# Moving buffer fills and a weight load of a four-layer transformer kernel into its first attention, and clearing its shared semaphores beside the next norm

## The chip, the cores and the metric

The kernel runs on one core of one Trainium2 chip. The metric is the device time in microseconds (us) of one execution. The kernel before was run three times: 2531.2, 2532.45 and 2537.93 us. A further execution was recorded by the profiler.

The engines are called as in the profile: PE (TensorE), with PEld for its weight loads, DVE (VectorE), ACT (ScalarE), POOL (GpSimd) and SP (SyncE, which here issues most of the DMAs and does nothing else). Each runs its own instruction stream and meets the others through semaphores.

## The reference, cut to what matters

```python
x = x + xattn0(layernorm(x), ctx)   # 16 heads of 64, with biases
x = x + moe0(layernorm(x))          # top-2 of 8 experts, a * sigmoid(b)
x = x + xattn1(layernorm(x), ctx)   # one head of 256, mask
x = x + ffn1(layernorm(x))          # ternary weights, gelu
x = x + xattn2(layernorm(x), ctx)   # 16 heads of 16, mask
x = x + moe2(layernorm(x))          # argmax of 8 experts, relu
x = x + xattn3(layernorm(x), ctx)   # 16 heads of 64, no bias
x = x + moe3(layernorm(x))          # shared expert plus top-2 of 8, silu
```

`x` has 2 x 512 tokens of 256 numbers, `ctx` 2 x 1024 tokens of 256; everything is float32. The keys and values of `xattn3` are `ctx @ Wk` and `ctx @ Wv`: they need nothing of `x`, so they can be computed at any earlier time.

## The kernel before, in words

**Stages and blocks.** `x` stays in on-chip memory as 8 tiles of 128 tokens. The eight sublayers run one after the other. Each consists of blocks (`nc.Block()`); a block holds one piece of program for each engine that takes part, and no engine starts the next block until all have ended this one. A sublayer with attention has two blocks: the norm (`layer_norm`, line 234) and the attention proper (line 324). A sublayer with experts has three: the norm, the routing (`route`, line 1173) and the experts (`routed_experts`, line 1583). The norms are counted here as the first to the eighth.

**A norm** (lines 251 to 321). SP issues the loads that the caller hands in. DVE takes the statistics (L269, L272), adds the epsilon (L274), waits for ACT's square root (L304), refines its inverse (L277 to L281), writes the normalised tiles `xn` (L283) and, where the attention has an output bias, adds it to `x` (L288). PE transposes `xn` 16 times into four PSUM banks (L319), which ACT (L307) and DVE (L292) copy to `xnT`. `xn` itself is not read again in a plain attention.

**The first norm** is handed `first_of_all` (line 368): SP issues the weights of the first group, then `first_loads` (line 209), which is the context `ctxT` in two halves (L212) and two fills of HBM buffers with zeros, `by_slot` and `result_by_slot`, 3 MB each (L216), and then the load of the keys' columns of the fourth attention's weights, `ahead_raw`, 1 MB in two DMAs (L1927).

**The first attention** (16 heads in 8 groups of two, two batches, so 16 phases: `first`, 14 of kind `mid` in a hardware loop, `last`). Within a phase PE computes scores (L629), DVE the negated row maxima (L938), ACT the exponentials (L811), PE transposes them (L670), ACT (L870) and DVE (L1088) copy these out of PSUM, and PE multiplies them with the values (L644). The projections of the next batch and the output product of the last one are put between these as fills, in the order of a table written by hand (`PAIR`). ACT takes the keys of a fill (L782, L803), POOL makes the low parts of queries and keys (L1136, L1139) and spreads the reciprocals of the row sums (L1121), which PE turns (L594) before DVE scales the output (L1022). The `last` phase has no projections. SP reloads the weights of the group after next once per two phases: L354 to L362 when the last value fill has been taken, L500 for the output weights.

**Products by parts.** A float32 product is made of three faster ones: a matrix is rounded to `fp32r` (the high part) and the rest subtracted (the low part). In the first attention ACT makes the high parts of `xnT` and `ctxT` (L875), DVE the low ones (L1094), POOL both of the weights (L1148, L1150).

**ContextAhead** (line 1902) computes keys and values of the fourth attention early, as 48 units: 32 of keys, then 16 of values. A unit is six matmuls of 512 columns into one of three PSUM banks (`project`, L1960), a copy by ACT into one of four stages (L1971), and a store to HBM that ACT issues (L1974, L1978); a stage is used again once its store has landed. The high parts of the weight are made by ACT (`high_parts`, L1934), the low ones by POOL (`low_parts`, L1940). The keys' parts are made in the second norm, the values' columns are loaded there into the same buffer once the keys' parts are ready (`load_values`), and the values' parts are made in the experts after unit 26. Units 0 to 6 run in the routing, 7 to 26 at the start of the experts, 27 to 47 at their end.

**The experts of the first layer.** SP issues the weights of two experts, the common down weights, waits until POOL's 16 scatters into `by_slot` have landed (L1627) and loads the sorted rows in three DMAs (L1640). PE runs units 7 to 26, then transposes the sorted rows (L1735), then works through the experts' tiles (L1750, L1758). At the end POOL gathers the results in 16 DMAs (L1719), DVE adds them to `x` (L1841), and PE and ACT run units 27 to 47. SP ends the block with a wait for the last stores (line 1706).

**Shared semaphores.** The stages use one set of semaphores, found by name (`shared`, line 134). After each of the eight sublayers `clear_shared` (line 141) opens a block of its own in which SP clears all that the sublayer used: 28 after each of the first three attentions, 28 after the first experts, 10 after the feed-forward, 27 after the second experts, 30 after the fourth attention and 42 at the end, ahead of the store of the output (L2028).

## Time and profile before

| | |
|---|---|
| three runs, us | 2531.2, 2532.45 (median), 2537.93 |
| the profiled execution, us | 2525.4 |
| its span in the trace, us | 2523.6 |
| busy in the span: PE, DVE, ACT, POOL | 83%, 51%, 39%, 13% |
| mean rate of the DMAs over the span | 49 GB/s |

The span is the time from the first to the last instruction recorded; the profiled execution's own time is 1.8 us more. Busy shares are means over stages that differ: the first attention keeps PE busy nearly all the time, the norms hardly use it. A row of the timeline gives the start, the busy time, the engine and line, the operation with its output and inputs, a count, and in brackets how long the engine was idle before it and what ended that. "PEq L143" as the releaser means that the engine was waiting for the barriers around the block of line 143.

### The profile page before, as it was taken

What the parts mean: (1) busy time and instruction counts of PE and PEld (TensorE: products, weight loads), DVE (VectorE), ACT (ScalarE), POOL (GpSimd) and SP (SyncE); (2) the same over time, 40 slices, a digit from 0 to 9 for tenths busy, and PEclk for the clock granted to TensorE, in tenths of its full rate; (3) what the DMA queues carried; (4) which work ended last, traced back from release to release, by engine and by line L of the source; (5) the groups of instructions that cost most, each with busy time, mean ns of one, the idle gap of its engine ahead of it and who ended that gap; (6) DMA issues with size and microseconds to landing.
All of it is one profiled execution on the core that took longest, in us unless ns stands there. A gap on an engine that the chain in (4) does not pass through costs nothing. (4 is left out here: it accounts for less than half of the span.)

```text
span 2523.6 us, 41164 instructions
## 1 busy us (share of the span) xinstructions
PE 2091.1 (83%) x14394; PEld 1588.8 (63%) x14395; DVE 1279.6 (51%) x2357; ACT 973.2 (39%) x1760; POOL 319.9 (13%) x360
## 2 busy tenths in 40 slices
PE   3999999997899696689998855389999994888964
PEld 2777777775787355455665534267677763788964
DVE  3566566664123445467777761366766664421111
ACT  2555455552333113255656521255555552110100
POOL 1111111111202000000100001211211112200002
PEclk9999999998899898789999977699999997899987
DMA  5000000002524300000000003201111101502231
GB/s 182 9 10 9 9 9 9 9 10 93 187 90 150 121 1 3 28 8 1 10 9 0 3 1 108 86 26 33 34 33 32 43 23 46 175 5 93 98 112 61
DMA packets 80739, 124.38 MB, mean 49 GB/s; under 512 B 10730, under 2 KB 61938, under 8 KB 77170
## 3 DMA queue, kind: packets, MB, share of 16 engines
q1 hardware_dynamic: 63768, 100.34, 12.1%
q10 hardware_dynamic: 13056, 12.59, 1.4%
q0 software_dynamic: 3840, 10.49, 1.3%
q8 instruction: 43, 0.70, 0.1%
q14 instruction: 32, 0.26, 0.0%
HBM read 91.27 MB, written 32.11 MB: 49 GB/s over the span
## 5 line engine op out<-in xcount | busy, mean ns | idle before, releaser
L670 PE MATMUL psum<-ident,L_prob 128*128 128x128 f32 x3136 | 423.0, 278 | 47.7 <-ACT L_probT L870 46.5
L670 PEld LDWEIGHTS psum<-ident,L_prob 128*128 128x128 f32 x3136 | 349.8, 142 | 161.7 <-ACT L_prob L811 78.6
L811 ACT ACTIVATE L_prob<-psum,L_negmax 128x1024 f32<-128x1024 f32 x256 | 285.4, 1115 | 335.4 <-DVE L_negmax L938 335.4
L1088 DVE COPY L_probT<-psum 128x512 f32<-128x512 f32 x392 | 270.7, 691 | 207.1 <-PE psum L670 206.6
L938 DVE TENSOR_REDUCE L_negmax<-psum 128x1 f32<-128x1024 f32 x256 | 301.6, 1220 | 121.7 <-PE psum L629 121.7
L644 PE MATMUL psum<-L_probT,L_V 128*64 128x256 f32 (+2 forms) x3200 | 349.5, 390 | 10.3 <-ACT L_probT L870 5.6
L629 PE MATMUL psum<-L_K,L_Q 64*128 64x512 f32 (+1 forms) x2048 | 295.5, 417 | 15.6 <-ACT L_prob L811 7.8
L644 PEld LDWEIGHTS psum<-L_probT,L_V 128*64 128x64 f32 (+2 forms) x3200 | 191.3, 131 | 149.6 <-issue 71.3
L870 ACT COPY L_probT<-psum 128x512 f32<-128x512 f32 x392 | 225.6, 576 | 138.2 <-PE psum L670 138.1
L629 PEld LDWEIGHTS psum<-L_K,L_Q 64*128 64x128 f32 (+1 forms) x2048 | 181.4, 188 | 77.8 <-issue 29.7
L811 ACT ACTIVATE L_prob<-L_prob,L_negmax 128x1024 f32<-128x1024 f32 x128 | 147.1, 1149 | 159.0 <-DVE L_negmax L958 157.1
L1750 PE MATMUL psum<-L3f_sortedT,L3f_up_sb 128*118 x1280 | 152.3, 283 | 33.4 <-DMA L3f_down_sb<-in_L3f_down 28.8
L954 DVE CUSTOM_DVE_ANT_0 L_prob<-psum,L_mbias 128x1024 f32<-128x1024 f32 x128 | 156.1, 1219 | 45.3 <-PE psum L629 45.3
L1750 PEld LDWEIGHTS psum<-L3f_sortedT,L3f_up_sb 128*118 128x118 f32 x1280 | 151.1, 191 | 36.1 <-issue 35.2
L1139 POOL TENSOR_TENSOR L_K<-L_k_raw,L_K 128x512 fp32r<-128x512 f32 x80 | 103.1, 1288 | 383.0 <-ACT L_K L803 382.8
L585 PE MATMUL psum<-L_wqkv,ctxT 128*128 128x128 f32 (+1 forms) x1088 | 142.4, 284 | 7.5 <-DVE L_V L999 3.9
L585 PEld LDWEIGHTS psum<-L_wqkv,ctxT 128*128 128x128 f32 x1088 | 131.1, 192 | 17.1 <-DVE L_V L999 5.5
L1121 POOL COPY L_rexp<-L_recip 128x256 f32<-128x256 f32 x84 | 34.3, 408 | 741.8 <-DVE L_recip L1015 732.8
L1784 ACT ACTIVATE L3f_gate<-psum 118x512 f32<-118x512 f32 x40 | 23.9, 597 | 223.3 <-PE psum L1750 223.3
L1813 DVE TENSOR_TENSOR L3f_hidden<-psum,L3f_gate 118x512 f32<-118x512 f32 x40 | 27.7, 692 | 158.6 <-PE psum L1750 158.6
L319 PE MATMUL psum<-ident,xn 128*128 128x128 f32 x128 | 34.5, 443 | 84.8 <-DVE xn L283 84.8
L1750 PE MATMUL psum<-L0f_sortedT,L0f_up_sb 128*128 x640 | 79.2, 285 | 10.7 <-issue 10.7
(333 smaller groups left out, 2679.0 us busy)
## 6 DMA issues: line engine op xcount, KB each, us to landing
L3f_up_sb<-in_L3f_up SPq DMA_DIRECT2D x8, 1888.0 KB
k_ahead<-ahead_stage ACTq DMA_DIRECT2D x32, 256.0 KB, 3.3
L0f_up_sb<-in_L0f_up SPq DMA_DIRECT2D x8, 1024.0 KB
L_k_raw<-k_ahead SPq DMA_DIRECT2D x16, 512.0 KB, 3.5
L3f_down_sb<-in_L3f_down SPq DMA_DIRECT2D x8, 944.0 KB
v_ahead<-ahead_stage ACTq DMA_DIRECT2D x16, 256.0 KB, 4.4
L_mraw<-in_L_mask SPq DMA_DIRECT2D x2, 2048.0 KB, 10.1
L_V<-v_ahead SPq DMA_DIRECT2D x16, 256.0 KB, 2.7
```

The costliest lines, as they stand in the source:

```text
L319: last = nc.tensor.transpose(bank[2 * k + h][:, j * P:(j + 1) * P], xn[:, 4 * h + j, k * P:(k + 1) * P], ident[:])
L585: last = nc.tensor.matmul(FB[:, i * cols:(i + 1) * cols], ctxT[:, kt, b * SK + t * P:b * SK + (t + 1) * P], wqkv[:, kt, 2 * cols:3 * cols] ...
L629: last = nc.tensor.matmul(S[two][n][:, :], Q[r, b, i, t * P:(t + 1) * P], K[r, b, j, n * N:(n + 1) * N], start=(m == 0), stop=(m == len(pr ...
L644: last = nc.tensor.matmul(o, V[:, b, kt, (h * rows if ncc == 1 else c * P): ((h + 1) * rows if ncc == 1 else (c + 1) * P)], probT[:, hf, h ...
L670: last = nc.tensor.transpose(TR[i][:, j * P:(j + 1) * P], prob[:, s % att.probs, kt * P:(kt + 1) * P], ident[:])
L811: nc.scalar.activation(prob[:, s % att.probs, :], src, ACT.Exp, bias=negmax[:, s:s + 1], accum_out=sums[:, s:s + 1]).then_inc(prob_ready, 1)
L870: nc.scalar.copy(probT[:, hf, h, 0:4, q * P:(q + 1) * P], TR[0][:, :].rearrange("p (k q) -> p k q", q=P)).then_inc(evac_act, 1)
L938: nc.vector.tensor_reduce(negmax[:, s:s + 1], SPAN[s % 2], AX_X, ALU.max, negate=True).then_inc(max_ready, 1)
L954: nc.vector.tensor_tensor_reduce(masked[:, s % att.probs, :], src, mb, 1.0, -3e38, ALU.add, ALU.max, top[:, s:s + 1]).then_inc(dve_chain, 1)
L1088: nc.vector.tensor_copy(probT[:, hf, h, 4:8, q * P:(q + 1) * P], TR[1][:, :].rearrange("p (k q) -> p k q", q=P)).then_inc(evac_dve, 1)
L1139: ins = nc.gpsimd.tensor_tensor(K[:, b, 1, cut], k_raw[:, cut], K[:, b, 0, cut], ALU.subtract)
L1750: last = nc.tensor.matmul(dst[m][:, t, :], up[:, c, hf * half + t, k, m, :], sortedT[:, k, bass.ds(g * P, P)], start=(k == 0), stop=(k == ...
```

## The change

1. The two fills of zeros leave `first_loads` and become `clear_slots`. SP issues them in the `first` phase of the first attention, after its weight loads. The load of the keys' columns follows them there, as four DMAs of 256 KB, into `xn` in place of a buffer of its own.
2. The high parts of the keys' columns are made by ACT in the `last` phase of the first attention, one after each of its first two pairs; the low parts by POOL in the same phase, between its two spreads.
3. In the second norm PE computes units 0 to 3 ahead of its transposes, and ACT takes units 0 and 1 ahead of its square root and 2 and 3 behind it. The routing runs units 4 to 10, the start of the experts 11 to 30, their end 31 to 47.
4. The values' columns are loaded in the experts, after the first weights and ahead of the wait for the scatters, as four DMAs. Their parts are made where they were.
5. There are two sets of shared semaphores, used in turn by the sublayers. The blocks that cleared them are gone; SP clears the set of the sublayer before in the next norm, after its loads. The last set is not cleared.

```diff
-        pool_of_sems, lately_used = {}, []
+        sets_of_sems, lately_used, retired, stage = ({}, {}), [], [], [0]
         def shared(name):
...
+            turn = stage[0] % 2
+            if name not in sets_of_sems[turn]:
+                sets_of_sems[turn][name] = sem(f"{name}{turn}")
+            lately_used.append(sets_of_sems[turn][name])
+            return sets_of_sems[turn][name]
-        def clear_shared():
-            with nc.Block() as block:
-                @block.sync
-                def _(sp):
-                    for s in lately_used:
-                        sp.sem_clear(s)
+        def end_stage():
+            retired.extend(lately_used)
             lately_used.clear()
+            stage[0] += 1
+        def clear_retired(sp):
+            for s in retired:
+                sp.sem_clear(s)
+            retired.clear()
...
+        def clear_slots(sp):
             sp.wait_ge(zeros_made, 1)
             for rows in (by_slot, result_by_slot):
...
                         if early:
                             early(sp)
-                        if kv:
-                            kv.load_values(sp)
-                    if kv:
-                        @block.gpsimd
-                        def _(pool):
-                            kv.low_parts(pool, 0)
+                        clear_retired(sp)
...
-                        if kv:
-                            kv.high_parts(act, 0)
                         act.wait_ge(ident_made, 3 + E)
                         nc.scalar.activation(sd_early[:], ones[:, 0:1], ACT.Sqrt)
+                        if kv:
+                            kv.take(act, 0, 2)
                         act.wait_ge(ln_var_ready, n + 1)
                         nc.scalar.activation(sd[:], ve[:], ACT.Sqrt).then_inc(ln_sd_ready, 1)
+                        if kv:
+                            kv.take(act, 2, 4)
...
                         if beside:
                             beside[1](pe)
+                        if kv:
+                            kv.project(pe, 0, 4)
...
                                 load_w(sp, g)
                                 sp.wait_ge(w_split, g + 1)
                                 load_wqk(sp, g + 1)
+                            if kv and kind == "first":
+                                clear_slots(sp)
+                                kv.load(sp, 0, xn)
...
                             takes_at(i, 2)
+                            if kv and kind == "last" and i < 2:
+                                kv.high_part(act, 0, i, xn)
...
                         if ph[0] != "first":
                             spread(count(ph, 2, 0))
+                        if kv and ph[0] == "last":
+                            kv.low_parts(pool, 0, xn)
...
                         sp.dma_start(down[:, 0], a[name + "_wo"]).then_inc(fixed_loaded, 16)
+                    if kv:
+                        kv.load(sp, 1, kv.raw)
                     sp.wait_ge(scattered, scattered_before + 16 * choices * TT)
...
-                kv.take(act, 7, 27)
-                kv.high_parts(act, 1)
+                kv.take(act, 11, 31)
+                for i in range(2):
+                    kv.high_part(act, 1, i, kv.raw)
...
-            def load(self, sp, m):
+            def load(self, sp, m, raw):
                 cut = slice((m + 1) * P, (m + 2) * P)
                 for kt in range(KT):
-                    sp.dma_start(self.raw[:, kt, :].rearrange("p (g c) -> p g c", c=P),
-                                 a["L3_wqkv"][0:8, :, kt, cut].rearrange("g p c -> p g c")).then_inc(self.loaded, 16)
+                    for i in range(2):
+                        sp.dma_start(self.halves(raw, i)[:, kt, :].rearrange("p (g c) -> p g c", c=P),
+                                     a["L3_wqkv"][4 * i:4 * i + 4, :, kt, cut].rearrange("g p c -> p g c")
+                                     ).then_inc(self.loaded, 16)
...
-            clear_shared()
+            end_stage()
```

## Rows read from the trace of the kernel before

**Rows 1.** Timeline of the first norm: start us, busy us, engine line, operation, idle before.

```profile
10.23 0.95 SPq L212 DMA_DIRECT2D ctxT<-in_ctxT  x2
...
11.90 11.20 SPq L216 DMA_DIRECT2D result_by_slot<-zeros  x1
...
16.95 1.29 DVE L292 COPY xnT<-psum 128x512 f32<-128x512 f32 x2
...
34.56 1.99 ACT L875 CAST L_x_high<-xnT 128x1024 fp32r<-128x1024 f32 x2 [18.04 <-PEq L245]
```

**Rows 2.** Timeline of SP, first norm and first attention.

```profile
31.46 2.68 SPq L1927 DMA_DIRECT2D ahead_raw<-in_L_wqkv  x1
...
93.14 0.55 SPq L362 DMA_DIRECT2D L_wqkv<-in_L_wqkv  x1
146.47 0.35 SPq L500 DMA_DIRECT2D L_wo<-in_L_wo  x1
```

**Rows 3.** Waits of SP at the norms' ends: total us, times, longest.

```profile
SPq L245 <- PEq L245: 62.4, 8, 12.9
```

**Rows 4.** L269, the norms' first DVE instruction: idle before it, us, times.

```profile
  PEq L143: 17.0, 7
```

**Rows 5.** Timeline of DVE at the start of norms three, four and five.

```profile
822.66 2.71 DVE L269 BATCH_NORM_STATS2 n_stats<-x 128x6 f32<-128x256 f32 x8 [4.50 <-PEq L143]
...
973.29 2.71 DVE L269 BATCH_NORM_STATS2 n_stats<-x 128x6 f32<-128x256 f32 x8 [2.15 <-PEq L143]
...
1038.92 2.71 DVE L269 BATCH_NORM_STATS2 n_stats<-x 128x6 f32<-128x256 f32 x8 [1.13 <-PEq L143]
```

**Rows 6.** Timeline of ACT in the units at the end of the experts.

```profile
798.46 0.59 ACT L1971 COPY ahead_stage<-psum 128x512 f32<-128x512 f32 x1 [0.77 <-PE psum L1960]
...
818.11 0.38 ACTq L1978 DMA_DIRECT2D v_ahead<-ahead_stage  x1
```

**Rows 7.** Timeline of the second norm and the routing.

```profile
586.60 2.71 DVE L269 BATCH_NORM_STATS2 n_stats<-x 128x6 f32<-128x256 f32 x8 [2.71 <-PEq L143]
587.70 4.65 POOL L1940 TENSOR_TENSOR ahead_k_low<-ahead_raw,ahead_k_high 128x1024 fp32r<-128x1024 f32 x2 [12.06 <-ACT ahead_k_high L1934]
...
590.02 2.35 DVE L274 TENSOR_SCALAR n_ve<-n_mv 128x8 f32<-128x8 f32 x1
...
599.66 6.96 PE L1376 MATMUL psum<-L0f_wg_sb,xnT 128*128 128x8 f32 x32 [1.05 <-PEq L245]
```

**Rows 8.** The same operations elsewhere: third norm on DVE, second routing on PE.

```profile
826.08 0.17 DVE L274 TENSOR_SCALAR n_ve<-n_mv 128x8 f32<-128x8 f32 x1
...
1494.64 4.94 PE L1376 MATMUL psum<-L2f_wg_sb,xnT 128*128 128x8 f32 x32 [1.05 <-PEq L245]
```

**Rows 9.** The context's tile: DMA issue to landing.

```profile
DMA to landing us min/median/max: 6.9/7.9/8.9
```

**Rows 10.** Timeline of the first attention's last phase: ACT, PE.

```profile
558.79 1.11 ACT L811 ACTIVATE L_prob<-psum,L_negmax 128x1024 f32<-128x1024 f32 x1 [2.42 <-DVE L_negmax L938]
...
569.54 0.38 PE L594 MATMUL psum<-ident,L_rexp 128*128 128x128 f32 x2
```

**Rows 11.** Windows: PE, PEld, DVE, ACT, POOL busy, PEclk, DMA share, GB/s.

```profile
585.00:586.00 1.00, 0.00 (x0) 0.00 (x0) 0.00 (x0) 0.00 (x0) 0.00 (x0) 0.76 0.00 0
```

**Rows 12.** Windows: values' load in the second norm; start of the experts.

```profile
594.00:596.00 2.00, 1.74 (x6) 1.09 (x6) 2.00 (x8) 0.35 (x1) 0.00 (x0) 0.50 0.99 291
...
622.00:640.00 18.00, 16.27 (x72) 13.15 (x71) 0.00 (x0) 6.46 (x11) 13.73 (x15) 1.00 1.01 367
...
643.00:658.00 15.00, 9.88 (x51) 7.93 (x50) 1.38 (x2) 6.91 (x11) 2.40 (x2) 0.97 0.93 316
```

**Rows 13.** Timeline of PE: the transposes of the sorted rows.

```profile
658.41 6.43 PE L1735 MATMUL psum<-ident,L0f_sorted_x 128*128 128x128 f32 x32 [4.86 <-DMA L0f_sorted_x<-by_slot]
```

**Rows 14.** Timeline of the kernel's end.

```profile
2514.21 1.67 DVE L1841 SCALAR_TENSOR_TENSOR x<-L3f_gathered_y,weights,x 128x256 f32<-128x256 f32 x4 [3.55 <-DMA L3f_gathered_y<-result_by_slot,take]
2518.80 0.39 SPq L2028 DMA_DIRECT2D out_x<-x  x1
```

More of the change, by code:

```diff
@@ L321, in _, with attention @@
                                 last.then_inc(ln_tr_ready, 1)
-        def attention(att, norm, bo=None, first=False, early=None, ctx_parts=None):
+        def attention(att, norm, bo=None, first=False, early=None, ctx_parts=None, kv=None):
             nm = att.name
@@ L1904, in __init__ @@
             def __init__(self, own):
-                self.own = own
+                self.own, self.raw = own, None
                 self.ctx = [sb("ctx_" + part, [P, KT, B * SK], F32R, own) for part in ("high", "low")]
-                self.raw = sb("ahead_raw", [P, KT, 8 * P], F32, own)
+                self.w = [[sb(f"ahead_k_{part}", [P, KT, 8 * P], F32R, own) for part in ("high", "low")], None]
                 self.loaded = sem("ahead_loaded")
@@ L1910, in __init__ @@
                 self.ready, self.taken = sem("ahead_ready"), sem("ahead_taken")
-            def begin(self):
-                own = self.own
-                self.w = [[sb(f"ahead_{kind}_{part}", [P, KT, 8 * P], F32R, own) for part in ("high", "low")]
-                          for kind in ("k", "v")]
-                self.stage = sb("ahead_stage", [P, STAGES, N], F32, own)
                 self.units = [("K", g, b, n) for g in range(8) for b in range(B) for n in range(SK // N)] \
                     + [("V", hf, b, t) for b in range(B) for t in range(4) for hf in range(2)]
-            def load_values(self, sp):
-                sp.wait_ge(self.split, 2)
-                self.load(sp, 1)
@@ L1924, in load, with begin, halves @@
-            def load(self, sp, m):
+            def begin(self):
+                self.raw = sb("ahead_raw", [P, KT, 8 * P], F32, self.own)
+                self.w[1] = [sb(f"ahead_v_{part}", [P, KT, 8 * P], F32R, self.own) for part in ("high", "low")]
+                self.stage = sb("ahead_stage", [P, STAGES, N], F32, self.own)
+            def halves(self, raw, i):
+                whole = raw[:] if raw is self.raw else raw[:].rearrange("p j d -> p (j d)").rearrange(
+                    "p (k c) -> p k c", k=KT)
+                return whole[:, :, i * N:(i + 1) * N]
@@ L1985, in build @@
             attention(Attention("L0", scale=1.0, bias=True, mask=None, fills=PAIR, **PAIRS), "n0", bo="L0_bo",
-                      first=True, early=lambda sp: kv.load(sp, 0), ctx_parts=kv.ctx)
-            clear_shared()
+                      first=True, ctx_parts=kv.ctx, kv=kv)
+            end_stage()
             kv.begin()
```

45 lines of the change are left out of this document (19 added, 26 removed).

## The prediction

> **What bounds the kernel now.** I read the page first: the span is 2523.6 us, with PE the busiest engine. The change touches no product inside an attention phase or an expert's tile, so what counts is the time between dense stretches, when the barriers hold PE. The timeline, read at each barrier, shows three kinds of it.
>
> The first norm is held by SP. DVE finishes its last copy at 16.95 + 1.29 = 18.24 us, but the attention's first instruction comes at 34.56, after ACT has been idle for 18.04 us [rows 1]. SP is what it waits for: one fill alone occupied SP for 11.20 us [rows 1], and the keys' load ended at 31.46 + 2.68 = 34.14 [rows 2]. At the ends of all eight norms together SP waited 62.4 us for others [rows 3], next to nothing of it here; in the other seven it has 8.9 us to spare on average.
>
> Second, seven norms begin with DVE idle for 17.0 us in sum [rows 4], because of the block that clears semaphores between two barriers. The single rows grow with the number of clears: 1.13 us with 10, 2.15 with 28 [rows 5]. That makes 1.02 / 18 = 0.057 us for a clear and 1.13 - 0.57 = 0.56 for two barriers, so one costs some 0.3. The third norm has 4.50, which 28 clears don't explain: ACT issued the last store at 818.11 [rows 6], when DVE was done at 822.66 - 4.50 = 818.16, and SP had still to wait for its landing.
>
> Third, the second norm. DVE's L274 took 2.35 us [rows 7] where the same operation takes 0.17 in the third norm [rows 8]; it ended at 592.37, with POOL's low parts (587.70 + 4.65 = 592.35) [rows 7]. And the routing's 32 small matmuls took 6.96 us [rows 7] against 4.94 in the second routing [rows 8].
>
> **The change, part by part.**
>
> *Front.* The norm then ends with DVE: 18.24 + 0.4 for the barrier (34.56 less SP's 34.14) = 18.65 instead of 34.56, a gain of **15.9**. The next thing that could be late is the context: issued by 10.23 + 0.95, landed at most 8.9 later [rows 1, 9], so by 20.1; ACT casts it 1.9 us after the block's start, at 20.5. The first weights were issued before it. Nothing is lost.
>
> *Fills and keys' load in the first attention.* SP issues them after the loads of 93.14 and has nothing else to do until 146.47 [rows 2]: 52.8 us. Before, fills and keys' load held it from about 11.2 to 34.1, so 22.9 us. Cost 0, with 29.9 to spare. Later weight loads wait in the same queue, but the first of them is issued when it has drained.
>
> *Keys' parts in the last phase.* ACT makes each half after a pair's second copy; its next exponential comes after an idle time of 2.42 us [rows 10], for a cast that takes half of ACT's 1.99 for the same 128x1024 pairs [rows 1]. POOL's two halves take 4.65 in sum [rows 7] and push its second spread to about 566.9, before PE turns it at 569.54 [rows 10]. DVE's work there reads PSUM, and its one small reciprocal of the phase comes just before POOL's second half. Cost 0; if that reciprocal did meet a half, it would wait at most 4.65 / 2 = 2.3.
>
> *Second norm.* The clears go: 28 x 0.057 + 0.3 = 1.9, say **1.8**. POOL's conflict goes: 2.35 - 0.17 = **2.2**. New ahead of ACT's square root are a unit's copy and store issue, twice. A unit costs 0.59 + 0.77 = 1.36 us at the high clock, by ACT's rhythm [rows 6]. Counted from DVE's start the table load and first root take 1.5, unit 1 is ready at 3.1 and ACT has stored it at about 4.1, where the variance is ready at 826.08 + 0.17 - 822.66 = 3.6 [rows 5, 8]: a loss of **0.5**. Unit 3 ends at 5.9, and the first tiles of `xn` come at 5.8, so PE's transposes aren't delayed. With PE busy from the start the clock should stay at 2.4 GHz, where now it falls in the gap (0.76 in the window 585 to 586 [rows 11]: halfway from 1.00 to 0.50, so at 585.5, 1.6 us after the attention's end at 586.60 - 2.71 = 583.89 [rows 7]; PE would now start some 0.5 after it) and reads 0.50, that is 1.2 GHz, when the transposes run [rows 12]. The first eight of them follow DVE's pace and the rest would be faster: **0.7** (bounds 0 and 1.3). The routing's matmuls come to 5.0, as in the second routing, a gain of **1.9** (bounds 0 and 2.0). The seven units in the routing stay seven: 0. Sum: 1.8 + 2.2 - 0.5 + 0.7 + 1.9 = **6.1**.
>
> *Values' load in the experts.* It moves 1 MB; in the norm it had the DMA engines nearly for itself, at 0.99 of them and 291 GB/s [rows 12], so it is 1.05 MB / 291 = 3.6 us of their time. At the start of the experts they have none free: share 1.01 from 622 to 640, 0.93 from 643 to 658 [rows 12], and PE then waits 4.86 us for the sorted rows [rows 13], so a delay is passed on. The nearest bounds are 0 (all fits into the 7% left and the gap between scatters and sorted load) and 3.6 (nothing fits). I take a loss of **3.0**, near the upper end, since the 15 us at 0.93 leave only 1. The Trainium skill, in "DMA: Bandwidth & Descriptors", section "Issuing engines are not separate DMA queues", says that DMAs of all issuing engines run on the same 16 engines and that another issuer saves only issue time. By that rule the load costs its whole 3.6, and the sum would be 0.6 smaller; the share of 1.01, reached by three issuers at once, agrees.
>
> *End of the experts and third norm.* PE has 17 units instead of 21, 4 x 1.36 = 5.4 us less, so the last store lands before DVE is done. The transition falls from 4.50 to 0.35: **4.1** (1.8 of it clears). The gathers meet fewer stores at the end: **0.5** (bounds 0 and 1).
>
> *The other five transitions.* From 17.0 [rows 4] less 4.50 and less the second norm's 2.71 [rows 5, 7] remain 9.8; five barriers of 0.35 stay: **8.0**. The clears go beside norms in which SP is idle (28 take 1.6, SP's mean slack is 8.9): 0.
>
> *The end.* From DVE's 2514.21 + 1.67 = 2515.88 to the store at 2518.80 are 2.92 [rows 14], 42 clears x 0.057 + 0.56 = 2.95 by the line above; one barrier stays: **2.5**.
>
> Sum: 15.9 + 6.1 - 3.0 + 4.1 + 0.5 + 8.0 + 2.5 = **34.1 us** less. The profiled execution took 2525.4 (its span and 1.8 around it); it becomes 2491.3. The median of the three runs is 7.05 above it, and I keep that distance: 2498.3, so **2498**.
>
> **The rivals.**
>
> *The clock falls at the second norm all the same.* Then a unit takes twice 1.36, 2.7 us, unit 1 is ready at 5.5 and stored at 6.5, the square root is 2.9 us late instead of 0.5, and unit 3 holds the transposes. For it: PE still idles at the barrier, after a tail of attention with many gaps. Against it: the fall now comes 1.6 us after the attention's end, and PE would be back after 0.5. Cost 2.4 + 0.7, so 2501. The Trainium skill, in "TensorE: Matmul & The Clock Gate", section "What's actually happening", says that the clock is set by how busy PE has been recently and that the moment varies from run to run, which speaks for this rival.
>
> *The experts lose more.* ACT's stores wait for the same engines, and its copies of the sorted rows come behind them, so the load may count twice, 7 instead of 3. For it: the share of 1.01 [rows 12]. Against: PE waits for the sorted rows, not for ACT [rows 13]. 2502.
>
> *The front is not SP's alone, or the barriers don't shrink.* If the attention's first phase waited for something else that lands late, the 15.9 are lost in part; if a transition cost its time without clears too, 10. Against: SP's end and the attention's start fit to 0.4 us [rows 1, 2], and 10 and 42 clears lie on one line [rows 5, 14]. If one holds, some 10 more: 2508. That the change doesn't do what it says is this case.
>
> *Slower than before: the fills block the first attention.* SP's loads of the next group stand behind 7.3 MB. It decides when SP is held for more than 52.8 us [rows 2] instead of 22.9; it would have to be held for 52.8 + 34 + 8 = 95 us to end slower by over 0.3%, at 7.3 MB / 95 = 77 GB/s. Against: the keys' load ran at 291 GB/s alone [rows 12]. It would give 2540 or more.
>
> **How the numbers follow.** A measurement of this kernel can tell about 0.3% (7.6 us) from no change. Forecast 0.62; clock 0.15; experts 0.11; front or barriers 0.08; blocked 0.02; the rest between them. The range holds the first three, with their bounds: downwards 3.0 of the experts, 0.6 of the transposes, 0.5 of the gathers, and 5 between runs (the three spread by 6.7), upwards to the experts' case and as much spread: 2488 to 2509. Of the cases only the last is slower, and the third alone might in part come within 0.3%: 0.96, 0.02, 0.02.
>
> **What the profile would show.** Right: the attention's first cast at about 18.7; DVE idle for 0.3 to 0.4 at each "PEq" of a norm's start; L274 in the second norm at 0.17; its routing matmuls in 5.0; the sorted rows' transposes later by some 3 relative to the block's start; the output's store 0.4 after DVE. Wrong: SP still issuing when the second group's weights are due; L938 or L1022 longer in the last phase; 0.50 as the clock at PE's first unit; the third norm still behind a store's landing.

## The result, and the profile after

The changed kernel took 2501.41 us (median of 4 runs, 2498.89 to 2508.7) beside 2535.19 for the kernel before on the same chip: ratio 0.9864, 95% interval 0.9824 to 0.9904. Run unedited on two more chips it took 2500.43 and 2495.34 us. Over its 12 runs the median is 2499.9; over 36 runs of the kernel before it is 2533.4. So the change is worth 33.5 us; the forecast was 34.1, and 2498 us.

The two profiled executions, however, are only 2525.4 - 2498.89 = 26.5 us apart. The comparison of their timelines therefore has two parts: what each edit did, and why the sum of these steps is larger than the difference of the two spans.

**The front.** In the first norm of the changed kernel, DVE's last copy and the attention's first cast:

```profile
16.76 1.29 DVE L293 COPY xnT<-psum 128x512 f32<-128x512 f32 x2
18.34 1.99 ACT L884 CAST L_x_high<-xnT 128x1024 fp32r<-128x1024 f32 x2 [2.01 <-PEq L252]
```

The copies end at 18.05 and the cast starts 0.29 later; ACT's idle time is 2.01 instead of 18.04 us [rows 1]. The cast is 34.56 - 18.34 = 16.2 us earlier (forecast 15.9). The fills and the keys' load stand here in SP's timeline of the first attention:

```profile
81.53 0.55 SPq L366 DMA_DIRECT2D L_wqkv<-in_L_wqkv  x1
82.13 0.60 SPq L223 DMA_DIRECT2D by_slot<-zeros  x1
82.77 5.98 SPq L223 DMA_DIRECT2D result_by_slot<-zeros  x1
88.79 13.40 SPq L1942 DMA_DIRECT2D xn<-in_L_wqkv  x4
134.91 0.36 SPq L504 DMA_DIRECT2D L_wo<-in_L_wo  x1
```

SP is through at 102.19, 32.7 us before it issues the next load. The windows of the same stretch (PE, PEld, DVE, ACT, POOL busy, PEclk, DMA share, GB/s) show that PE's busy time doesn't feel the traffic: it is 19.88 of 20 us at a DMA share of 0.91, and the kernel before has the same 19.88 and 20.00 us in these two windows at shares of 0.09 and 0.01:

```profile
80.00:100.00 20.00, 19.88 (x140) 13.96 (x140) 11.92 (x17) 9.64 (x19) 4.53 (x5) 1.00 0.91 305
100.00:120.00 20.00, 20.00 (x153) 15.51 (x150) 12.48 (x17) 9.83 (x18) 0.53 (x2) 1.00 0.34 87
```

**The second norm**, timeline of DVE, ACT and PE; first the copy of the logits in the kernel before:

```profile
606.66 0.22 DVE L1263 COPY L0f_lg<-psum 128x64 f32<-128x64 f32 x1 [7.32 <-PE psum L1376]
```

The same stretch after the change:

```profile
575.55 2.71 DVE L270 BATCH_NORM_STATS2 n_stats<-x 128x6 f32<-128x256 f32 x8 [0.32 <-PEq L336]
...
578.97 0.17 DVE L275 TENSOR_SCALAR n_ve<-n_mv 128x8 f32<-128x8 f32 x1
...
579.61 0.21 ACT L304 ACTIVATE n_sd<-n_ve 128x8 f32<-128x8 f32 x1 [0.42 <-ACT ahead_stage L1985]
...
585.87 4.89 PE L1387 MATMUL psum<-L0f_wg_sb,xnT 128*128 128x8 f32 x32 [1.05 <-PEq L252]
...
590.79 0.23 DVE L1274 COPY L0f_lg<-psum 128x64 f32<-128x64 f32 x1 [5.24 <-PE psum L1387]
```

The barrier costs 0.32 us instead of 2.71, L275 takes 0.17 instead of 2.35, the root is 0.42 late behind unit 1's store issue, and the routing's matmuls take 4.89 instead of 6.96 [rows 7]. From the attention's end to the copy of the logits it is 15.6 us where it was 22.8 (606.66 - 583.89): 7.2 gained. The matmuls are the part that varies: 4.89, 6.10 and 4.97 us in the three profiles of the changed kernel, so the stretch gains 7.2, 6.0 and 7.2. The 2.35 us belonged to DVE's small operation meeting POOL's large one. The Trainium skill, "SBUF — State Buffer", section "SBUF: two separate sides", says that GpSimd and some kinds of DVE operation (those in a two-port mode or with two inputs from SBUF) share a port pair that one of them holds for a whole instruction; the trace agrees, as L274 ended with POOL's work [rows 7].

**The sorted rows**, SP and PE at the start of the experts:

```profile
609.12 12.10 SPq L1942 DMA_DIRECT2D ahead_raw<-in_L_wqkv  x4
...
646.13 5.57 PE L1748 MATMUL psum<-ident,L0f_sorted_x 128*128 128x128 f32 x32 [6.14 <-ACT L0f_sortedT L1789]
```

SP needs 12.10 us to issue the values' load. It is through at 621.22, 9.9 us before it issues the loads of the sorted rows (631.15, when POOL's scatters have landed), so SP's queue is not what delays them. The wait in front of the second set of transposes is 6.14 us where it was 4.86 [rows 13], and its releaser has changed: it is ACT's copy of the first set (L1789), which stands behind the units' copies and the values' high parts in ACT's stream. ACT in turn waits there for a stage, that is for the landing of an earlier unit's store; its longest such wait was 3.25 us before. Here it is with the load in the experts, and then with the load back in the norm (an experiment below):

```profile
640.17 0.59 ACT L1985 COPY ahead_stage<-psum 128x512 f32<-128x512 f32 x1 [4.80 <-DMA k_ahead<-ahead_stage]
```

```profile
634.69 0.59 ACT L1985 COPY ahead_stage<-psum 128x512 f32<-128x512 f32 x1 [2.57 <-DMA k_ahead<-ahead_stage]
```

So in this profile the load costs time through the stores of the units and ACT; in the third profile the three waits there (2.51, 1.26 and 1.99 us) are for the sorted rows themselves. Counted from the logits, the first transposes are 2.4 us later than before, the first of DVE's copies behind the wait 3.6, and the experts' own first matmuls, where the delay is passed on, 2.7 (655.67 - 590.79 against 668.82 - 606.66):

```profile
668.82 6.42 PE L1750 MATMUL psum<-L0f_sortedT,L0f_up_sb 128*128 x32 [3.97 <-issue]
```

```profile
655.67 5.46 PE L1763 MATMUL psum<-L0f_sortedT,L0f_up_sb 128*128 x32 [3.97 <-issue]
```

**The other norms and the end.** The third norm's row, and the end:

```profile
803.91 2.71 DVE L270 BATCH_NORM_STATS2 n_stats<-x 128x6 f32<-128x256 f32 x8 [0.33 <-PEq L1611]
```

```profile
2490.23 1.67 DVE L1855 SCALAR_TENSOR_TENSOR x<-L3f_gathered_y,weights,x 128x256 f32<-128x256 f32 x4 [3.49 <-DMA L3f_gathered_y<-result_by_slot,take]
2492.17 0.40 SPq L2041 DMA_DIRECT2D out_x<-x  x1
```

Idle times of 4.50, 2.15 and 1.13 us [rows 5] are now 0.33, 0.32 and 0.32; over the norms four to eight 7.9 us went. The store starts 0.27 us after DVE's end instead of 2.92 [rows 14]: 2.65. DVE's waits for the gathers at the end of the first experts sum to 18.3 us instead of 18.9: 0.6.

One of these norms gives its gain back. In the second routing (it follows the sixth norm) the same 32 small matmuls that took 4.94 us before [rows 8] now take

```profile
1468.17 6.96 PE L1387 MATMUL psum<-L2f_wg_sb,xnT 128*128 128x8 f32 x32 [1.05 <-PEq L252]
```

The granted clock reads 0.50 from 1468 to 1475.5, where the kernel before has 0.73 over these matmuls: 2.0 us lost, against 1.8 gained at that norm's barrier. It is no accident of one execution: they take 6.96 or 6.97 us in all eleven profiles of kernels with two sets of semaphores, the three of the changed kernel among them, and 4.94 and 4.92 in the two with one set (the kernel before, and "One set again" below). In the last routing they took 5.21 and 5.11 us with one set; with two, 5.28 and 5.22 in the first two profiles of the changed kernel and 6.96 in the other nine. Why the clock rises later without the clears is not shown.

**What is not in these steps.** They add up to 16.2 + 7.2 - 2.7 + 0.6 + 4.2 + 7.9 + 2.65 - 2.0 = 34.05, and the spans differ by 26.6. The missing 7.4 us show when stretches are compared with the waits at the barriers left out (us):

| stretch | before | changed, three profiles | the other nine |
|---|---|---|---|
| first cast to first maxima | 22.1 | 26.8, 20.8, 20.8 | 20.0 to 25.1 |
| from there to the first attention's end | 527.3 | 530.1, 528.5, 530.4 | 528.0 to 531.3, and 551.5 with the fills fourfold |
| sixth norm and second experts | 126.3 | 131.5, 131.7, 134.2 | 131.1 to 133.0 |
| seventh norm and fourth attention | 491.1 | 498.2, 498.3, 496.5 | 494.5 to 498.2 |
| eighth norm to the end | 418.0 | 409.1, 412.5, 411.4 | 408.6 to 418.4 |

In two of these stretches the profile before is 3 to 7 us shorter than all twelve others, the two sets' 2.0 us allowed for. The twelve include the two experiments that each have one half of the change and none of the other ("The two sets alone" and "One set again"), so a cause in the change would have to sit in each of its halves. The profiled execution before, 2525.4 us, also lies below all 36 runs of that kernel (lowest 2527.69), 8.0 below their median, while the one after, 2498.89, lies 1.0 below its own. Most likely the profile before is an unusually fast execution; the runs don't show why. The last row goes the other way: 2.65 of its 8.9 us are the clears at the end, the rest is not explained.

The first row can be followed. In the first profile of the changed kernel, a window, two of its projections, and a group of 16 matmuls behind them:

```profile
24.00:30.00 6.00, 4.55 (x10) 2.52 (x9) 2.07 (x3) 0.57 (x1) 1.27 (x1) 1.00 0.00 0
```

```profile
27.06 0.63 PE L544 MATMUL psum<-ctx_low,L_w_high 128*128 128x512 f32 x1
27.48 0.63 PE L544 MATMUL psum<-ctx_high,L_w_low 128*128 128x512 f32 x1
...
33.88 3.78 PE L592 MATMUL psum<-L_wqkv,ctxT 128*128 128x128 f32 x16 [0.78 <-ACT L_k_raw L789]
```

The same group in the third profile:

```profile
31.36 2.05 PE L592 MATMUL psum<-L_wqkv,ctxT 128*128 128x128 f32 x16 [0.78 <-ACT L_k_raw L789]
```

The same 16 matmuls take 3.78 us in the one and 2.05 in the other. The clock column of the first reads 1.00, but its matmuls of 512 columns start 0.43 us apart from 22.72 us on, about twice the 0.23 between those of the second norm, where the clock reads 1.00; so the engine ran at its lower level, 1.2 GHz, and the column can't be trusted there: the spacing of equal matmuls has to be read instead. In the second and third profiles only the first six of these matmuls are at that level. The first pair's maxima then stand on DVE at

```profile
45.11 2.35 DVE L947 TENSOR_REDUCE L_negmax<-psum 128x1 f32<-128x1024 f32 x2
```

in the one and at

```profile
39.16 2.35 DVE L947 TENSOR_REDUCE L_negmax<-psum 128x1 f32<-128x1024 f32 x2
```

in the other, 6 us apart, behind casts that both start at 18.34.

### The profile page after: what moved, and what is told of

It is laid out like the page before. It is cut to its first block and busy times, and to the rows that moved or that the text cites. A ratio compares the mean times of both kernels' runs of the same rounds, so it can differ in the third digit from the quotient of the medians.

```text
span 2497.0 us, 41038 instructions
## 1 busy us (share of the span) xinstructions
PE 2099.4 (84%) x14394; PEld 1591.9 (64%) x14395; DVE 1277.9 (51%) x2357; ACT 973.6 (39%) x1760; POOL 320.2 (13%) x360
## 5 line engine op out<-in xcount | busy, mean ns | idle before, releaser
L651 PE MATMUL psum<-L_probT,L_V 128*64 128x256 f32 (+2 forms) x3200 | 351.1, 389 | 10.5 <-ACT L_probT L879 6.0
L1763 PEld LDWEIGHTS psum<-L3f_sortedT,L3f_up_sb 128*118 128x118 f32 x1280 | 149.8, 190 | 34.4 <-issue 33.5
L592 PE MATMUL psum<-L_wqkv,ctxT 128*128 128x128 f32 (+1 forms) x1088 | 149.2, 292 | 7.5 <-DVE L_V L1008 3.9
L592 PEld LDWEIGHTS psum<-L_wqkv,ctxT 128*128 128x128 f32 x1088 | 137.6, 200 | 17.6 <-DVE L_V L1008 5.6
```

The costliest lines, as they stand in the source:

```text
L592: last = nc.tensor.matmul(FB[:, i * cols:(i + 1) * cols], ctxT[:, kt, b * SK + t * P:b * SK + (t + 1) * P], wqkv[:, kt, 2 * cols:3 * cols] ...
L651: last = nc.tensor.matmul(o, V[:, b, kt, (h * rows if ncc == 1 else c * P): ((h + 1) * rows if ncc == 1 else (c + 1) * P)], probT[:, hf, h ...
L1763: last = nc.tensor.matmul(dst[m][:, t, :], up[:, c, hf * half + t, k, m, :], sortedT[:, k, bass.ds(g * P, P)], start=(k == 0), stop=(k == ...
```

## The experiments

All ran beside the kernel before; where two are compared across chips, the changed kernel's median of 12 runs, 2499.9 us, is the reference.

**The changed kernel twice more**

> The changed kernel, not edited, for a second profile. Theory: the waits that the change took away are gone in every execution (first cast of the attention near 18.3 us, third norm without a store wait), but where the granted clock reads 0.50 is not fixed by the program, so stretches of PE work (the fourth attention, the last feed forward) come out some us apart between two profiles of this one kernel, and the total gain over the kernel before is 31 to 37 us in the timed runs. Rival: the clock's low stretches come with the change itself; then they stand at the same places in this profile as in the first (attention tail from 564.9 to 571 us, low for 10 us more in the first attention), and the fourth attention again takes about 7 us more than before.

Measured: 2500.43 us (2499.81 to 2502.53). The first cast came at 18.54 us, the first maxima at 39.35, the second norm at 568.14 us, 7.4 us earlier than in the first profile, and the third norm's idle time was 0.33. Yet the time is 1.2 us longer than that of the first profiled execution: the lead of 7.4 us was 5.7 at the third norm, 2.4 at the sixth and gone at the end. One sign of the rival came, too: the fourth attention is again about 7 us longer than in the profile before. But by the table above all twelve profiles other than that one have 3 to 7 us more there.

> The changed kernel once more, not edited, as the measure on the same chip for the two kernels beside it, and for a third profile. Theory (the first attention's start varies with the place of the clock's low stretch, and with nothing else): the first cast again near 18.5 us, and the first pair's maxima anywhere between 39 and 45 us; a median of 2499 to 2503 us. Rival: maxima at one of the two places seen, with the same place in both kernels beside it.

Measured: 2495.34 us (2494.12 to 2499.56), first maxima at 39.16 us; the median lies below the 2499 to 2503 that was expected. The attention's tail varies, too, but not between these two: its last 32 products with the values take 5.57, 4.27 and 5.45 us in the three profiles of the changed kernel (the clock reads 0.50 from 566 to 570 us of the first, and at the same place in the work, 560 to 564 us, of the third), and 3.67 before. With the values' load in the norm and with PE kept busy (both below), whose programs in the tail are the changed kernel's, they take 3.67 again, so the keys' parts aren't the cause. One kernel's profiled executions differ by more within a stage than most edits are worth. The Trainium skill, in "TensorE: Matmul & The Clock Gate", section "What's actually happening", says that the point at which the clock changes differs from run to run; the first attention's start agrees. The gain is 33.5 us over the medians: the theory's 31 to 37.

**The two sets alone, in the kernel before**

```diff
-        pool_of_sems, lately_used = {}, []
+        sets_of_sems, lately_used, retired, stage = ({}, {}), [], [], [0]
...
-            clear_shared()
+            end_stage()
...
+                        clear_retired(sp)
                         if kv:
                             kv.load_values(sp)
```

> The kernel before with the two sets of shared semaphores alone (no clear as a block of its own, clears beside the next norm's work); fills, keys and values as before. Theory: each of the seven stage boundaries gives back about 1.6 us (later norms) and the end 2.5 us, together 12 to 15 us less than the kernel before, and the first attention starts as late as before (first cast near 34.5 us). Rival (the clears cost the same in their new place, since SP's loads for the next stage wait behind them): 0 to 4 us less.

Measured: 2519.14 us beside 2534.13, ratio 0.995 (0.993 to 0.997): 15.0 us less, at the theory's upper end. Timeline of ACT at the first attention and of DVE at the third and the fifth norm:

```profile
35.13 1.99 ACT L880 CAST L_x_high<-xnT 128x1024 fp32r<-128x1024 f32 x2 [18.93 <-PEq L249]
...
818.24 2.06 DVE L274 BATCH_NORM_STATS2 n_stats<-x 128x6 f32<-128x256 f32 x6 [2.82 <-PEq L1605]
...
1031.42 2.71 DVE L274 BATCH_NORM_STATS2 n_stats<-x 128x6 f32<-128x256 f32 x8 [0.32 <-PEq L1454]
```

The front is as late as before, the fifth norm's barrier is down to 0.32, and the third norm still waits 2.82 us. The waits that fell at the norms and the end sum to some 14.6 us, so SP's clears beside a norm show no cost of their own; what the missing blocks cost is in the second and the last routing, whose matmuls take 6.96 us each here.

**One set again, in the changed kernel**

```diff
-            end_stage()
+            clear_shared()
...
-                        clear_retired(sp)
```

> The changed kernel with one set of shared semaphores again, cleared in a block of its own after each stage and at the end; fills, keys, values and the four units as changed. Theory (the parts of the change add up): the two sets alone took 15 us off the kernel before, so this one is 12 to 15 us slower than the changed kernel, 2513 to 2516 us, with 1.8 to 2.3 us of DVE's idle time at the starts of the norms and the first cast of the attention still near 18.5 us. Rival (the work moved to the front hides barriers, or the sets' gain depends on it): under 10 us or over 18 us slower.

Measured: 2513.85 us (2508.87 to 2524.24) beside 2533.59: 13.9 us above the changed kernel's 2499.9, though 18.5 above the 2495.34 that it had on this same chip, which is the rival's side of the line (over 18). The first cast stands at 18.50 us. The fourth and the fifth norm's barriers are back at 2.15 and 1.13 us:

```profile
961.72 1.41 DVE L265 BATCH_NORM_STATS2 n_stats<-x 128x6 f32<-128x256 f32 x4 [2.15 <-PEq L143]
...
1027.59 0.75 DVE L265 BATCH_NORM_STATS2 n_stats<-x 128x6 f32<-128x256 f32 x2 [1.13 <-PEq L143]
```

All but the sets gave 2533.59 - 2513.85 = 19.7 us, the sets alone 15.0: 34.7 for the halves, against 33.5 for the whole over all chips and 38.3 on this one. They add up as far as such medians can tell, which is a few us.

This kernel also shows what the short barrier does for the second norm, the one place where the prediction's rival of the clock turns up. With the clears back, PE's first unit comes 3.48 us after its last work, not 1.05:

```profile
574.33 0.77 PE L1969 MATMUL psum<-ctx_high,ahead_k_high 128*128 128x512 f32 x1 [3.48 <-PEq L143]
```

The clock reads 0.50 from 574.3 to 577, where the first profile of the changed kernel has 1.00 (575.5 to 578). The price was smaller than the rival's: ACT's square root is 0.43 us late, as in the changed kernel. The second routing's matmuls are back at 4.92 us:

```profile
1483.11 4.92 PE L1382 MATMUL psum<-L2f_wg_sb,xnT 128*128 128x8 f32 x32 [1.05 <-PEq L248]
```

**The fills back in the first norm**

```diff
                     if first:
                         first_loads(sp)
+                        clear_slots(sp)
...
                             if kv and kind == "first":
-                                clear_slots(sp)
                                 kv.load(sp, 0, xn)
```

> The changed kernel with the two slot fills back in the first norm, behind the first loads; the keys' load stays in the attention. Theory (the first attention starts when SP is through with the first norm's issues): SP is held by the fills until about 23 us, the first cast comes near 23.5 to 25 us and not at 18.3 us, and the kernel is 5 to 7 us slower than the changed one. Rival (the keys' load alone was the brake, or the context's landing): the first cast stays near 18.5 us and the time is that of the changed kernel.

Measured: 2504.78 us (2499.88 to 2509.83), 4.9 us above the changed kernel. SP and ACT in the first norm:

```profile
11.88 11.75 SPq L223 DMA_DIRECT2D result_by_slot<-zeros  x1
```

```profile
24.05 1.99 ACT L884 CAST L_x_high<-xnT 128x1024 fp32r<-128x1024 f32 x2 [7.76 <-PEq L252]
```

SP's end at 23.63 is followed by the cast 0.42 later, and the cast is 5.7 us later than in the changed kernel: the front is SP's and nobody else's. The other 10.5 of the 16.2 us belong to the keys' load, which stayed in the attention.

**The fills four times in the first attention**

```diff
-            for rows in (by_slot, result_by_slot):
-                sp.dma_start(...).then_inc(slots_cleared, 16)
+            for n in range(4):
+                sp.wait_ge(slots_cleared, 32 * n)
+                for rows in (by_slot, result_by_slot):
+                    sp.dma_start(...).then_inc(slots_cleared, 16)
```

> The changed kernel with the two slot fills made four times one after the other in the first attention, each round waiting for the landing of the last, so that SP is held for some 40 us more ahead of the keys' load. Theory of the prediction (a hold of SP below 52.8 us is hidden there, from L504's last loads at 82 us to those at 135 us; beyond it the next weights are late): four rounds with the keys' load hold SP some 50 to 70 us, so the time is that of the changed kernel or up to 15 us more, by as much as the hold passes 52.8 us, and the first attention's matmuls beside it are not slowed. Rival (the fills take something from the attention in proportion to their traffic): the attention is longer by 3 us or more even where the next loads are not late.

Measured: 2519.37 us (2514.05 to 2526.69), 19.5 us above the changed kernel. SP was held longer than I had reckoned, from 77.45 to 158.52 us, 81 us. Windows and PE's timeline:

```profile
80.00:100.00 20.00, 19.88 (x141) 14.90 (x140) 11.29 (x16) 10.38 (x21) 4.26 (x4) 1.00 0.95 328
100.00:120.00 20.00, 19.95 (x152) 14.30 (x151) 13.43 (x18) 8.92 (x16) 1.70 (x2) 1.00 0.95 318
120.00:140.00 20.00, 20.00 (x151) 15.63 (x150) 10.83 (x16) 11.37 (x22) 4.79 (x5) 1.00 0.90 299
140.00:160.00 20.00, 3.98 (x33) 2.37 (x31) 3.49 (x5) 2.92 (x5) 0.40 (x1) 0.73 0.99 317
```

```profile
164.42 2.08 PE L617 MATMUL psum<-L_wo,L_OT 128*128 128x256 f32 x4 [20.44 <-DMA L_wo<-in_L_wo]
```

For 60 us with the DMA engines filled PE loses nothing; then one wait of 20.4 us for the output weights, issued at 158.91, makes up the whole loss. The rival, a cost by traffic, falls; the mechanism that I gave to "slower than before" is real. Its threshold is later than I put it: with 81 us held and 20.4 lost, the hold could be some 61 us by this estimate, not 52.8, since the weights are issued ahead of their need.

**The keys' parts twice**

```diff
+                for n in range(2 - m):
+                    if n:
+                        act.wait_ge(self.high, 2 * i + 1)
-                nc.scalar.copy(self.w[m][0][:, :, i * N:(i + 1) * N], self.halves(raw, i)).then_inc(self.high, 1)
+                    nc.scalar.copy(self.w[m][0][:, :, i * N:(i + 1) * N], self.halves(raw, i)).then_inc(self.high, 1)
```

and the same for the low parts on POOL.

> The changed kernel with both parts of the keys' weights made twice in the first attention's last phase (two more copies of 1.99 us or so on ScalarE, two more subtractions on POOL). Theory (they cost nothing there, the 3 us that the attention's tail took longer in the first profile are the clock's): the end is at most 1 us later. Rival (the two copies on ScalarE push the last phase's copies for TensorE out, and TensorE's idle time there brings the low clock): the attention ends 2 to 4 us later.

Measured: 2500.25 us (2490.23 to 2504.36). ACT's timeline in the last phase of the changed kernel, then with the parts twice:

```profile
544.61 1.05 ACT L1948 CAST ahead_k_high<-xn 128x1024 fp32r<-128x1024 f32 x1
547.14 1.12 ACT L818 ACTIVATE L_prob<-psum,L_negmax 128x1024 f32<-128x1024 f32 x1 [1.47 <-DVE L_negmax L947]
```

```profile
543.11 2.13 ACT L1951 CAST ahead_k_high<-xn 128x1024 fp32r<-128x1024 f32 x2
545.62 1.12 ACT L818 ACTIVATE L_prob<-psum,L_negmax 128x1024 f32<-128x1024 f32 x1 [0.39 <-DVE L_negmax L947]
...
557.73 0.37 ACT L801 COPY L_rall<-psum 128x256 f32<-128x256 f32 x1 [1.00 <-PE psum L601]
```

Each cast is taken out of idle time; even with two of them ACT waits 0.39 us before its exponential. Only POOL's spread, with four subtractions ahead of it, comes late, and ACT waits 1.0 us behind it. Made once, the parts cost nothing that the runs can tell. (A copy on ScalarE takes 2.13 / 2 = 1.07 us; the 1.99 of the expectation is the row of two.)

**The values' load back in the second norm**

```diff
                         if early:
                             early(sp)
+                        if kv:
+                            kv.load(sp, 1, kv.raw)
                         clear_retired(sp)
...
-                    if kv:
-                        kv.load(sp, 1, kv.raw)
                     sp.wait_ge(scattered, scattered_before + 16 * choices * TT)
```

> The values' load goes from the experts back to the second norm, ahead of the clears. Theory (the load stands in the way of the sorted rows on SP's queue): PE's idle time before the first transposes of the sorted rows falls from about 7.4 to about 4 us, so 3 to 3.6 us less than the changed kernel; the eight issues in the norm cost nothing there, if SP waits for nothing in them. Rival (the load takes the DMA engines' time from somebody wherever it stands, or the load behind the stores of the routing's projections is what is late): the idle time stays near 7 us, or the routing ends later by as much.

Measured: 2495.1 us (2491.82 to 2502.09), against 2500.43 for the changed kernel on the same chip. SP in the norm, PE at the sorted rows:

```profile
572.65 2.08 SPq L1942 DMA_DIRECT2D ahead_raw<-in_L_wqkv  x4
...
640.02 6.27 PE L1748 MATMUL psum<-ident,L0f_sorted_x 128*128 128x128 f32 x32 [3.97 <-ACT L0f_sortedT L1789]
```

The four issues take 2.08 us here and 12.10 in the experts, PE's idle time falls to 3.97, still behind ACT's copy, and from the logits to the third norm it is 210.5 us instead of 213.1 and 213.6 in the first two profiles of the changed kernel. That the load costs 3 us or more where it stood is borne out; that it did so by standing in the way on SP's queue is not, as SP was through with it 9.9 us before it issued the sorted rows' loads.

**Units 0 to 3 out of the norm**

```diff
-                        if kv:
-                            kv.take(act, 0, 2)
...
-                        if kv:
-                            kv.project(pe, 0, 4)
```

(and `take(2, 4)`; the later counts are 0 to 6, 7 to 26 and 27 to 47 again)

> The changed kernel with its first four projections of the context out of the second norm; the routing and the experts have as many as in the kernel before, and the last four fall at the experts' end. Theory: PE idles through the norm, the transposes take about 0.7 us more, the clock reads near 0.5 when the routing's matmuls come and these take near 7 us instead of 5.2 (1.9 us), and the third norm waits for the last stores again (2 to 4 us): 4 to 7 us slower than the changed kernel. Rival (the clock at the routing is not set by the work in the norm): the routing's matmuls stay near 5.2 us and only the third norm's wait comes back, 2 to 4 us.

Measured: 2505.74 us (2504.06 to 2511.56), 5.8 above the changed kernel. A window of the norm, the routing's matmuls, the third norm:

```profile
576.00:584.00 8.00, 4.35 (x16) 3.05 (x16) 5.75 (x24) 1.38 (x3) 0.00 (x0) 0.50 0.00 1
```

```profile
584.16 6.96 PE L1381 MATMUL psum<-L0f_wg_sb,xnT 128*128 128x8 f32 x32 [1.05 <-PEq L252]
...
806.89 0.75 DVE L270 BATCH_NORM_STATS2 n_stats<-x 128x6 f32<-128x256 f32 x2 [2.48 <-PEq L1605]
```

The clock reads 0.50 where it read 1.00 with the units (576 to 584 us of the first profile), the matmuls take 6.96 us again, and the third norm waits 2.48, of which 0.33 is the barrier. The four units buy both.

**PE kept busy ahead of the first projections**

```diff
                 def _(pe):
+                    if first:
+                        pe.wait_ge(ident_made, 2)
+                        for n in range(20):
+                            nc.tensor.transpose(bank[4][:, 0:P], ident[:], ident[:])
```

> The changed kernel with 20 transposes of the identity on TensorE ahead of the first projections (their result is read by nobody). Theory (the low clock at the first attention's start follows an idle TensorE): with the engine busy from about 17 us on, the low clock ends earlier, the first maxima come 2 to 5 us earlier than 45 us, and the time is 1 to 5 us less. Rival (the clock's low stretches at the start fall anywhere, whatever TensorE does before): the time is that of the changed kernel within 1 us, or above it by up to 2 us if the transposes still run when the first cast is there.

Measured: 2494.97 us (2492.28 to 2498.07), first maxima at 38.23. PE's timeline:

```profile
18.30 3.88 PE L747 MATMUL psum<-ident 128*128 128x128 f32 x20 [2.20 <-PEq L252]
...
22.66 0.47 PE L544 MATMUL psum<-L_x_high,L_w_high 128*128 128x512 f32 x1 [0.48 <-issue]
22.96 0.39 PE L544 MATMUL psum<-L_x_low,L_w_high 128*128 128x512 f32 x1
```

The first projections run at the high clock at once (0.39 us each, where the profiles without the transposes have 0.63), and the maxima are 1 us ahead of the best and 7 ahead of the worst of the changed kernel's three profiles. The stretch from the first cast to these maxima is 20.0 us here and in the next kernel, and 20.8 to 26.8 in the other eleven profiles. But the median is that of the changed kernel on its third chip, 2495.34. By the times alone the gain is open.

**Both together**

> The values' load in the second norm and the 20 transposes of the identity ahead of the first projections, both in the changed kernel. Theory: the two gains lie in different stages and add up, 3 us from the sorted rows and 3 to 6 us from the first attention's start: 2490 to 2495 us, 6 to 9 us less than the changed kernel. Rival (both medians were low by the spread between executions): 2497 to 2501 us.

Measured: 2491.57 us (2489.44 to 2493.93), ratio to before 0.9831 (0.9813 to 0.985). All five runs lie below all twelve of the changed kernel (lowest 2494.12); against its 4 runs on the same chip the medians differ by 3.8 us, against all 12 by 8.3. First maxima at 38.37, from the logits to the third norm 209.4 us. It beats both kernels; whether by 4 us or by 8 the runs don't settle.

## Why the prediction was right, and where its sizes were off

*Front*: 15.9 forecast, 16.2 measured, and the moved fills brought back 5.7 of it in the trace, 4.9 in the time. *Fills and keys' load*, 0: PE's 19.88 of 20 us. *Keys' parts*, 0: doubling them cost nothing that the runs can tell.

*Second norm*: 6.1 forecast, 7.2 measured (6.0 in the second profile). The mis-sized term is the barrier: I let the 28 clears count 1.8 and left 0.9 of the 2.71 standing, and 0.32 stayed. The other terms held to 0.3 in the first profile: 2.18 for the conflict, 0.42 late for the root, 2.07 for the matmuls, and 1.0 left over for the transposes, where I had 0.7. In the second profile the matmuls gave only 0.9.

*Values' load*: -3.0 forecast. From the logits to the third norm the three profiles of the changed kernel have 213.1, 213.6 and 212.6 us, four more with the same program in this stretch (fills back, PE kept busy, fills four times, parts twice) 216.5, 215.8, 215.0 and 213.1, and the two with the load in the norm 210.5 and 209.4. Against the median of the seven, 213.6, undoing it gave 3.1 and 4.2. So the size was right, and the 7 us of the rival were too many. But the rival's path was the one taken in the first profile: ACT's stores wait, and its copies of the sorted rows come behind them. My ground against it, that PE waits for the sorted rows and not for ACT, held for the kernel before and the third profile, not for the first two; that the size came out is in part luck.

*Third norm*: 4.1 forecast, 4.2 measured. Taking the four units out brought back 2.48 - 0.33 = 2.15 of it; the rest is the clears'. *Gathers*: 0.5 forecast, 0.6. *Five other barriers*: 8.0 forecast, 7.9. *End*: 2.5 forecast, 2.65.

*What the sum had at nothing*: that the clears' blocks could do anything but cost time. Without them the second routing's matmuls run wholly at the low clock and take 2.0 us more, and in nine of eleven profiles the last routing's take 1.7 to 1.9 more. I looked at the clock behind the second norm alone.

*The base of the sum* was its weakest place. I took one profiled execution as exact and kept its distance of 7.05 us to the median. For the median that came out: 2499.9 measured, 2498 forecast. But the steps that the sum names, measured against that profile, make 36.05, the second routing takes 2.0 off, and the stretches have further differences of several us that the runs don't assign to a cause, so that 34.1 came so close to 33.5 is in part luck. The profile before was 8.0 us below its median; the one after lies 1.0 below its own, at 2498.89 and not at the 2491.3 that the sum against the profile before would have it. The terms that I named for the range give 2489 at its lower end, not 2488, and with the same 5 us of spread 2507 at its upper, not 2509.

The place of the low clock moves the first attention's start by 6 us between executions of the same kernel. The rival of the clock, fallen at PE's first unit, did not occur in the three profiles of the changed kernel, which all have the first projections of the norm at the high clock; with the clears back it did. Nor did the case of slower than before occur, whose mechanism only the fourfold fills brought out.

## What to carry to other kernels

A load or fill in front of a barrier costs what it holds the issuing engine; the same bytes under the dense matmuls of the first attention, where the DMA engines had nothing else to do, cost nothing until the queue held back a load that was due, so the reckoning there is one of the queue's slack. Where the engines are full already, as at the start of the experts, a load of 1 MB cost some 3 us. Bookkeeping between barriers (28 semaphore clears, 1.8 us) goes beside work that has slack; then look at the matmuls behind each shortened wait, as one of the norms here gave all of it back to a lower clock. And where two profiles differ in a stretch that the edit doesn't touch, profile one kernel twice before explaining it, the kernel before as well as the one after.

## What the runs showed of the hardware

The issue of four DMAs of 256 KB took SP 2.08 us in the norm and 12.10 in the experts, where the DMA engines were full [rows 12]; the keys' four took 13.40 behind the fills and 2.49 at the same place with the fills moved away. The clock column can read 1.00 where matmuls of 512 columns start 0.43 us apart, at the start of a record; their spacing doesn't mislead. The second routing's 32 small matmuls took 4.94 and 4.92 us behind a norm with a barrier of 2.15 us, and 6.96 behind one of 0.32. In three executions of one kernel the first attention's first maxima came at 39.16, 39.35 and 45.11 us, though the cast before them differed by 0.2 us.
